# Row scatters of a two-group mixture of experts issued in twos, each two after both of the two before have landed

**Profile.** The page is one execution under the profiler, slowest core; times in us unless marked ns, Lnnn a source line. Parts: engine busy times, 40 slices in busy tenths (PEclk is TensorE's granted clock), DMA queues, the critical chain, the costliest instruction groups (busy, mean ns, idle before and its releaser), DMA issues.

```text
span 1148.5 us, 22123 instructions
## 1 busy us (share of the span) xinstructions
PE 977.0 (85%) x6993; PEld 586.7 (51%) x6993; DVE 773.7 (67%) x1851; ACT 501.4 (44%) x825; POOL 371.7 (32%) x423
## 2 busy tenths in 40 slices
PE   3677997688798999899999999998999877998782
PEld 3547986553233444344444344443333555988651
DVE  6666766457767688686787777878682566767443
ACT  1123653330145565445665456555457322655230
POOL 5676646133500500004000022000201367646254
PEclk9798998896669999899999899999799868999886
DMA  9513554135120231301213003140000012555312
GB/s 303 161 50 110 167 143 124 40 109 125 39 44 3 72 89 25 63 3 48 76 39 86 3 15 103 44 85 3 1 3 3 1 40 74 170 149 141 104 53 62
DMA packets 84263, 85.39 MB, mean 74 GB/s; under 512 B 11732, under 2 KB 73444, under 8 KB 81700
## 3 DMA queue, kind: packets, MB, share of 16 engines
q1 hardware_dynamic: 50950, 55.28, 18.3%
q0 software_dynamic: 8192, 16.79, 5.1%
q10 hardware_dynamic: 25024, 12.06, 3.5%
HBM read 52.48 MB, written 37.45 MB: 78 GB/s over the span
## 4 chain that ended last, share of the span: by engine, by line
PE 47%; DMA 21%; issue 13%; DVE 10%; POOL 2%; DVEq 2%; ACT 2%; POOLq 1%; ACTq 0%; SPq 0%
PE banks L1578 10%; PE banks L1548 10%; DMA region_c<-sorted_y,pos 8%; PE banks L1561 8%; DMA region_a<-sorted_y,pos 8%; PE banks L1474 4%; PE banks L1487 4%; DMA sorted_x<-region_b,pos 3%; DVE nmax L1191 3%; PE banks L1551 2%; PE banks L1564 2%; ACT work L877 1%; PE banks L1376 1%; PE banks L1607 1%; DMA xld<-sorted_x 1%
## 5 line engine op out<-in xcount | busy, mean ns | idle before, releaser
L877 ACT ACTIVATE work<-banks 128x1024 f32<-128x1024 f32 (+3 forms) x384 | 297.9, 812 | 279.3 <-PE banks L1564 204.7
L1191 DVE TENSOR_REDUCE nmax<-banks 128x1 f32<-128x512 f32 (+3 forms) x432 | 275.6, 668 | 65.6 <-PE banks L1548 37.1
L1548 PE MATMUL banks<-ks,qs 75*128 75x512 bf16 (+3 forms) x576 | 192.8, 363 | 29.9 <-DVE nmax L1191 16.6
L1078 DVE SCALAR_TENSOR_TENSOR work<-work,banks 128x512 f32<-128x512 f32 x156 | 106.7, 685 | 100.2 <-ACT work L758 66.9
L1578 PE MATMUL banks<-work,vaug 128*9 128x512 f32 (+3 forms) x1536 | 169.1, 514 | 0.0
L1561 PE MATMUL banks<-qs,ks 78*128 78x512 bf16 (+3 forms) x576 | 161.8, 344 | 2.9 <-ACT work L877 2.9
L1191 DVE TENSOR_REDUCE nmax_late_keys<-banks 128x1 f32<-128x384 f32 (+3 forms) x176 | 111.7, 642 | 64.7 <-PE banks L1551 58.8
L1548 PEld LDWEIGHTS banks<-ks,qs 75*128 75x128 bf16 x576 | 57.0, 101 | 188.8 <-DVE nmax L1191 93.2
L653 POOL DMA_INDIRECT sorted_x<-region_b,pos x128 | 126.5, 988 | 69.4 <-DMA sorted_x<-region_b,pos 48.8
L1487 PE MATMUL banks<-region_c,work 128*128 128x128 f32 x736 | 103.8, 286 | 28.1 <-DVE work L1078 28.1
L1487 PEld LDWEIGHTS banks<-region_c,work 128*128 128x128 f32 x736 | 94.4, 200 | 31.7 <-issue 29.5
(11 more groups left out here) (160 smaller groups left out, 1213.8 us busy)
## 6 DMA issues: line engine op xcount, KB each, us to landing
xld<-sorted_x SPq DMA_DIRECT2D x92, 128.0 KB
sorted_y<-ysb ACTq DMA_DIRECT2D x92, 128.0 KB
qs<-q_scr SPq DMA_DIRECT2D x36, 192.0 KB
ks<-k_scr SPq DMA_DIRECT2D x36, 192.0 KB
q_scr<-qp SPq DMA_DIRECT2D x20, 256.0 KB, 3.2
k_scr<-kp SPq DMA_DIRECT2D x12, 256.0 KB, 3.0
region_c<-q_scr SPq DMA_DIRECT2D x12, 192.0 KB
region_c<-k_scr SPq DMA_DIRECT2D x12, 192.0 KB
```

Of the source, the lines that this page charges most:

```text
L877: nc.scalar.activation(pT[s % 2][pair][:, :, 0:w], ps_s[pair][:, :, 0:w], ACT.Exp).then_inc(s_e, 1)
L1191: nc.vector.tensor_reduce(dst, ps_1[n % 2][:, 0:len(pieces) * w].rearrange("p (h j) -> p h j", j=w), axis=AXX, op=ALU.max, negate=True).th ...
L1548: last = mm(dst, qs[g][0:PASS1_ROWS, h, it * P:(it + 1) * P], ks[g][0:PASS1_ROWS, h, j0:j0 + w], start=True, stop=not diagonal)
```

**Timings so far.**

- median of 3 runs: 1151.38 us (1150.14 to 1154.22)
- the profiled execution: 1150.2 us, span 1148.5 us
- PE busy: 977.0 us (85%)
- DVE busy: 773.7 us (67%)
- ACT busy: 501.4 us (44%)
- POOL busy: 371.7 us (32%)
- L653, the scatters: x128, 126.5 us busy, 988 ns each, 69.4 us idle before them
- L667, the gathers: 64 into region_a, 64 into region_c, 64.9 and 60.8 us busy
- mean granted clock of PE: 0.906

**Task.**

```python
xf = x.reshape(N, D)                                   # N = 4096 rows, D = 128
gates = jax.nn.softmax(xf @ router_w, axis=-1)         # 14 routed experts
top_v, top_i = jax.lax.top_k(gates, 2)
masked = jnp.zeros_like(gates).at[jnp.arange(N)[:, None], top_i].set(top_v)
masked = masked / (masked.sum(axis=-1, keepdims=True) + EPS)
# _ffn: h = xn * rsqrt(mean(xn * xn) + RMS_EPS) * rw; silu(h @ W1) @ W2, hidden 256
routed = jax.vmap(lambda rw_, W1_, W2_: _ffn(xf, rw_, W1_, W2_))(rms_w, w1, w2)
routed_out = jnp.einsum('end,ne->nd', routed, masked)
shared = jax.vmap(...)(rms_w_s, w1_s, w2_s).sum(0)     # 2 shared experts
return routed_out + shared
...
x = x + 0.5 * ffn(layernorm(x))
x = x + attention(layernorm(x))                        # 16 heads of 8, causal, position bias
x = x + 0.5 * ffn(layernorm(x))
```

**Modification.** Before a scatter of an even number, the kernel now waits for all transfers issued so far on both semaphores, that is for both scatters before it; a scatter of an odd number waits for nothing. Before, each scatter waited for its own semaphore, that is for the last but one. The count waited for is the same expression, and the gathers are as they were.

```diff
                 for t in range(GT):
                     for k in range(TOP_K):
                         n = MOVES * SCATTERS[GROUPS * f + r] + TOP_K * t + k
-                        if n >= MOVE_SEMS:
-                            pool.wait_ge(s_moved[n % MOVE_SEMS], 16 * (n // MOVE_SEMS))
+                        if n >= MOVE_SEMS and k == 0:
+                            for i in range(MOVE_SEMS):
+                                pool.wait_ge(s_moved[i], 16 * (n // MOVE_SEMS))
                         nc.gpsimd.indirect_dma_start(
                             out=sorted_x[r], out_offset=bass.IndirectOffsetOnAxis(ap=pos[r][:, k, t:t + 1], axis=0),
                             in_=xh_tile(r * GT + t), in_offset=None).then_inc(s_moved[n % MOVE_SEMS], 16)
```

**Forecast.** GpSimd's queue of scatters was taken to bound both passes where the change acts; 28 us for the first pass and 28.5 us for the second were summed to 56 us on 1151.4, giving 1208 us, range 1190 to 1226.

**Effect.** New time over old: 1.0729, so slower.

The changed kernel takes 1235.83 us (median of 10 runs, 1231.4 to 1238.38) against 1151.29 us of the kernel before beside it: ratio 1.0729, 95% interval 1.0706 to 1.0753. It is slower by some 84 us; the forecast was 57 us.

What follows compares the result with a forecast made beforehand.

Steps and rivals of the forecast that it cites:

- the forecast mechanism: Scatters on GpSimd: waiting for both lengthens a period of two from 2.52 to about 3.78 us, 20 us for a group.
- the fourth step: Both passes: 19 + 19 - 10 = 28 us in the first; 18.5 nearly in full, then 20 less 9.6, 28.5 us, in the second.
- The scatters bound the kernel where the change acts, in both passes: GpSimd's queue: first group's scatters hold back the pair loop, second group's its second half and the first gathers.
- A second scatter lands 2.24 us after its issue, as one alone: Scatters issued 1.26 us apart: the second still takes 2.24 us to land; the load behind the last scatter shows 2.25 us.
- From landing to the next start it is 0.28 us: GpSimd's scatters: the next start comes 0.28 us after the second landing, within a period of 1.26 + 2.24 + 0.28 us.
- The forecast's terms for the second pass, 18.5 + 20 - 9.6: Second pass: first group's 18.5 us nearly in full, second group's 20 us, less 9.6 us of GpSimd's idle; given as 28.5 us.
- The 10 us of idle time ahead of the gathers take up 10 us: GpSimd ahead of the gathers: idle of 10.1 us in the first pass and 9.6 us in the second absorbs that much.

**Why the kernel became slower, and where the prediction fell short.**

The main cause: the scatters are a serial chain on GpSimd's queue, and the change made each two of them take 4.26 us instead of 2.52 in undisturbed stretches. The scatters of the first pass now take from 49.6 to 189.6 us, 140.0 us from first start to last instead of 92.9, and those of the second pass 137.1 us instead of 88.9. From these 95 us to the result: idle time ahead of the first gathers took up 12.6 (3.9 and 8.7), 5.2 came back between the passes, and 4.5 were lost at the two ends (the first scatter starts 1.2 us later, and from the second pass's first gather to the end it is 128.9 us instead of 125.6). That is the 82 us between the spans of the two profiled executions, 84 by the medians. The lengthening has two parts:

1. *The two no longer overlap with the two before.* Before, the landing of a scatter (2.24 us) ran under the issue of the next one (1.26 us). Now the second one's landing lies open: 1.26 + 2.24 + 0.27 = 3.77 us for two. With the same two waits written in the other order the kernel had just this period and took 1206.56 us, ratio 1.049: some 55 us of the 84. This was the whole of the forecast mechanism. That its sum (1208 us) is met by that run within 2 us is in part luck, as the fourth step below shows.
2. *The wait that ends last stands in the wrong place.* The instruction that carries the scatter holds one of the two waits, the other becomes an instruction of its own ahead of it in the sequencer (the page counts 63 instructions more). In the changed kernel that is the late one (the second scatter's). The next scatter then starts 0.76 us after the landing instead of 0.27. That is 0.48 us for each of the 63 twos that wait, 30 us; the runs show 29 us (1235.83 against 1206.56). This part the prediction did not have.

The steps of the prediction, one by one:

- *The scatters bound the kernel where the change acts, in both passes.* Right: TensorE's wait for the loads of sorted rows ahead of the pair loop's transposes grew to 96.6 us, from 7.3, and the chain of waits of the kernel after runs through the scatters of both groups in both passes.
- *A second scatter lands 2.24 us after its issue, as one alone.* Right: 2.24 us in the chain of the kernel after.
- *From landing to the next start it is 0.28 us.* This step failed. 0.28 us was taken from the kernel before, where the one wait rode on the scatter, and it was carried over to a scatter with two waits. With the late wait standing alone it is 0.76 us. Taking the kernel before and adding a wait that had long been met shows it apart from everything else: with the real wait riding on the scatter the kernel took 1151.88 us, ratio 0.9987, a two at about 2.53 us; with the real wait standing alone it took 1167.01 us, ratio 1.0147, a two at 3.00 us. The cost of a second wait as such is nothing that can be measured; the cost is in which wait is the late one. The kernel before had a case of it already, at the first gather of group 1 in the second pass, where the landing of the last store ends a wait that stands alone (its chain, start, length, what):

```profile
1090.48 1.84 DMA sorted_y<-ysb
1092.32 0.03 POOLq L666
1092.35 0.72 issue
1093.07 3.76 DMA region_c<-sorted_y,pos
```

- *Group 0's loss counts nearly in full, group 1's less some 10 us of idle time in each pass: 28 and 28.5 us.* The sum came out, but by errors that cancelled. In the kernel with the period of 3.77 us the scatters of the two passes took 124.5 and 123.2 us from first start to last, 31.6 and 34.3 us more than before, where 38 and 38.5 had been forecast. Beside the pair loop's transfers a two had taken some 3.1 us already (group 1's in the first pass: 47.5 us for 15.5 twos) and now took some 4.0, so it grew by 0.9 us and not by 1.26. Against that, idle time took up 12.6 us and not 19.7. The second pass began 25.7 us late (949.12 against 923.46), where 28 had been forecast, and the span grew by 55.6 us, where 57 had been. (The forecast's terms for the second pass, 18.5 + 20 - 9.6, make 28.9 and not 28.5; at 1208 us that changes nothing.) With the change in group 1 alone the kernel took 1185.62 us, 33 us more, so the second group too lies open.
- *The 10 us of idle time ahead of the gathers take up 10 us.* About right in the second pass only: there the first gather starts 1.80 us after the last scatter, where it was 10.5, so 8.7 us were taken up. In the first pass it is 7.49 us (189.61 to 197.10), in every run whose scatters set it, within 0.15 us. A memset and a drain lie between them, and the drain holds GpSimd's sequencer until 5.3 us after the memset's record has ended. It did so in the kernel before too, until 147.94 us, inside the 10.1 us that were read as idle. So only 3.9 us were free there. Why the drain takes so long is not shown.
- *Two terms that the forecast did not have.* From the last gather of the first pass to the layer norm of the attention's next batch GpSimd's timeline has 42.9 us in the kernel before and 44.0 us in the equally fast kernel with a long-met wait added, but 37.9 to 38.8 us in the four kernels that come there late. That gives back some 4 to 5 us. TensorE's mean granted clock in that stretch was 0.76 of full speed before (310 to 352 us) and 0.86 in the changed kernel (354 to 391.7 us). Whether the clock is the cause isn't settled. In the other direction, the stretch from the second pass's first gather to the end grew by 3.3 us in the changed kernel and by 4.4 us in the one with the two waits exchanged: from first start to last, group 0's gathers took 55.1 and 55.3 us there, and 51.0 before.

The Trainium skill, Perfetto Trace Analysis, section "DMA Instruction — SWDGE (GPSIMD)", describes an instruction of this kind as being pushed into a wait queue and waiting there, while the sequencer goes on decoding. Its section "Identifying Dependency Chains" says that an instruction that waits for several engines may have separate semaphore instructions put ahead of it. The traces agree with both, here with two semaphores of one queue: the long-met separate waits begin before the first scatter has started, though the first of them belongs to the third; and it is 0.27 us from landing to start where the late wait is on the scatter itself, and a sequencer instruction followed by 0.72 us where it is not. That the 0.48 us between them are spent on decoding and handing over the scatter, which could not be done while the sequencer stood at the separate wait, is the reading of these numbers and was not measured by itself.

**What to carry to other kernels.**

Before an operation is given two waits, find out which of them ends last, and make that the one that rides on the instruction; the one already met may stand alone. In these kernels the wait written first rode on the instruction and the one written last stood alone. Here the mere order of the two waits was worth 29 us of 1236. And a queue whose transfers take about as long as two issues (2.24 us against 2 x 1.26) is balanced with a depth of two taken one by one; a wait for both leaves the last landing open at every step, and its price is to be counted from landing to next start with the waits as they will be placed, not as they were.

**What the runs showed of the hardware.**

- From the landing of a scatter to the start of a waiting one on GpSimd: 0.27 us if the wait is on it, 0.76 us if the wait stands alone ahead (both with GpSimd idle for over 1.5 us before; 0.76 us also with 0.78 us of idle time). A separate wait already met: no measurable cost (ratio 0.9987, 0.9955 to 1.0019).
- The landing of a scatter of 128 rows of 512 bytes took 2.24 us, whether the one before it had been issued 1.26 us ahead or others kept coming; beside the pair loop's loads and stores it took 2.2 to 3.0 us in the changed kernel.
- After the last scatter, a memset and a drain the first gather of the program started only 7.49 us later, against 1.80 us without them in the second pass. The drain's record lasts until 5.3 us after the memset's has ended, in the kernel before as in the changed one. A drain on GpSimd behind the layer norm's first small operation (L606 in the kernel before) took 2.92 us after a row of gathers, twice, and 0.28 to 0.44 us in the ten other places, where no gathers had run just ahead of it. What GpSimd does in that time stays open.
